# Attention inside a transformer block on one core: value matmuls cut into four pieces, v_op built earlier, one normalisation moved

### Which function is being tuned?

```python
mod = (_silu(L0_c) @ L0_wmod).reshape(B, 6, 1, -1)
sa, ca, ga, sb, cb, gb = (mod[:, i] for i in range(6))
ga = (2 * (ga >= 0) - 1) * jnp.maximum(jnp.abs(ga), 0.25)    # gb in the same way
h = _layernorm(x) * (1 + ca) + sa
q, k, v = (split_heads(h @ W) for W in (Wq, Wk, Wv))          # (4, 16, 512, 8)
qc, kc = q - q.mean(-1, keepdims=True), k - k.mean(-1, keepdims=True)
cov = jnp.einsum('bhsd,bhtd->bhst', qc, kc) / 8
var_comp = q_var[..., :, None] * k_var[..., None, :] / 8      # q_var, k_var: variances with ddof=1
attn = jax.nn.softmax(cov + var_comp, axis=-1)
x = x + ga * (merge_heads(jnp.einsum('bhst,bhtd->bhsd', attn, v)) @ Wo)
h = _layernorm(x) * (1 + cb) + sb
top_vals, top_ids = top_k(h @ router_w.T + router_b, 2); p = softmax(top_vals)
for e in range(8):       # the tokens that chose e, at most 256
    y = (h @ W[e]) * _silu(h @ V[e]) @ W_out[e];  out[tokens] += y * p
x = x + gb * out
```

### Which lines change?

`values` computes its 512 columns in four pieces of 128 and is called behind each of the four key matmuls of a step, with the same waits at its first piece. GpSimd writes the `v_op` of groups 0 and 1 of the next batch before the scatters of the batch that it is at, and those of groups 2 and 3 behind them (all of batch 1 up front). Batch 3 is normalised by four ScalarE activations, with a bias that VectorE computes, where VectorE did it in four operations behind its first row maximum. The two transposes that stood in the place of each pair of query matmuls at the end of the loop (`stay_warm` in `queries`) are left out.

```diff
--- before.py
+++ after.py
@@ -69,6 +69,7 @@
     MAX_ROW = QK_ROWS
     KS = MAX_ROW + 2
     LEAD = PT + 6
+    PV_PIECES = 4
     VAR0 = NPAIR * D
     KVAR = 32
 
@@ -123,6 +124,7 @@
         var_eps = sb("var_eps", [P, NT])
         rstd = sb("rstd", [P, NT])
         root = sb("root", [P, NT])
+        shift1 = sb("shift1", [P, TB])
         hT = sb("hT", [P, 2, S])
         qk = sb("qk", [P, B, 2, S])
         sq = sb("sq", [P, 2, 2, S])
@@ -239,7 +241,7 @@
         s_y = [sem(f"s_y{b}") for b in range(B)]
         s_out = [sem(f"s_out{b}") for b in range(B)]
         dve_step, pool_step = sem("dve_step"), sem("pool_step")
-        wide_ok = sem("wide_ok")
+        wide_ok, shift1_ok = sem("wide_ok"), sem("shift1_ok")
         ident_ok, consts_ok, sums_ok, stack_clear, empty_ok, vop_clear, tok_ok, idx_ok = (
             sem(n) for n in ("ident_ok", "consts_ok", "sums_ok", "stack_clear", "empty_ok", "vop_clear", "tok_ok",
                              "idx_ok"))
@@ -581,16 +583,22 @@
                             bounds_check=SLOTS - 1, oob_is_err=False).then_inc(s_scat[b % 2], 16)
 
             pool.wait_ge(s_clear, 16 * (NEMPTY + NCLEAR))
+            def next_values(b, groups):
+                for g in groups:
+                    pool.wait_ge(pv_mm, ((b - 1) * G + (g + 1)) * TB)
+                    v_operand(b, g)
+
+            next_values(1, range(G))
             for b in range(1, B + 1):
-                if b < B:
-                    for g in range(G):
-                        pool.wait_ge(pv_mm, ((b - 1) * G + (g + 1)) * TB)
-                        v_operand(b, g)
+                if b > 1 and b < B:
+                    next_values(b, range(G - 2, G))
                 if b == 1:
                     split(3)
                 jobs = JOBS[b - 1:b] if b < B else LAST_JOBS
                 tokens(b - 1)
                 for step in (roots, rows, scatter):
+                    if step is scatter and b + 1 < B:
+                        next_values(b + 1, range(G - 2))
                     for job in jobs:
                         step(job)
 
@@ -631,6 +639,15 @@
                                      scale=mod_col[:, 1, b:b + 1]).then_inc(ht_ok, 1)
                 if b <= EARLY:
                     mod_rows(b)
+
+            def norm1(b):
+
+                act.wait_ge(shift1_ok, 1)
+                for t in range(TB):
+                    k = b * TB + t
+                    last = nc.scalar.activation(xn[:, k, :], x_sb[:, k, :], ACT.Identity, bias=shift1[:, t:t + 1],
+                                                scale=rstd[:, k:k + 1])
+                last.then_inc(xn_ok, 1)
 
             modulate(0)
             for b in range(B):
@@ -649,6 +666,7 @@
                     modulate(b + 1)
                 elif b == EARLY:
                     mod_rows(b + 1)
+                    norm1(b + 1)
                 if b == 0 or b >= EARLY:
                     act.wait_ge(v_mm, b + 1)
                     nc.scalar.activation(v_raw[:, b, :, :], ps[:, v_bank(b), :].rearrange("p (t e) -> p t e", e=E), ACT.Copy
@@ -1101,10 +1119,17 @@
                 elif now == (3, 2, 1):
                     carry_round(b - 1)
 
+            def shift(b):
+
+                tiles = slice(b * TB, (b + 1) * TB)
+                dve.wait_ge(rstd_ok, b + 1)
+                nc.vector.scalar_tensor_tensor(shift1[:, :], mv[:, tiles, 0], -1.0, rstd[:, tiles], ALU.mult, ALU.mult
+                                               ).then_inc(shift1_ok, 1)
+
             for n in range(LEAD - 1):
+                if n == 1:
+                    shift(B - 1)
                 row_max(n)
-                if n == 0:
-                    norm1(3)
                 if n == PT:
                     split_low(0)
             for b in range(B):
@@ -1292,8 +1317,6 @@
                 if n >= UNITS * PT:
                     if n == UNITS * PT + 2:
                         pe.wait_ge(max_ok, UNITS * PT)
-                    if n >= UNITS * PT + 2:
-                        stay_warm(2, SPARE_BANK)
                     return
                 u, h, t = n // PT, n // TB % HP, n % TB
                 if n % PT == 0:
@@ -1323,18 +1346,22 @@
                 mm(ps[:, bank, :], k_op[rows, g, h, t * P:(t + 1) * P], q_op[rows, g, h, :],
                    start=True, stop=True).then_inc(key_mm, 1)
 
-            def values(u, g, t):
-
-
-                pe.wait_ge(exp_ok, (u * TB + t + 1) * HU)
-                if t == 0:
-                    pe.wait_ge(vop_ok, u + 1)
-                    if u > 0 and u % 2 == 0:
-                        pe.wait_ge(ot_ok, u // 2)
+            def values(u, g, t, piece):
+
+
+                if piece == 0:
+                    pe.wait_ge(exp_ok, (u * TB + t + 1) * HU)
+                    if t == 0:
+                        pe.wait_ge(vop_ok, u + 1)
+                        if u > 0 and u % 2 == 0:
+                            pe.wait_ge(ot_ok, u // 2)
+                cols = slice(piece * S // PV_PIECES, (piece + 1) * S // PV_PIECES)
                 for h in range(HU):
-                    last = mm(ps[32 * h:32 * h + 32, PV_BANK, :], v_op[:, g, t, h, :], probs[:, t % 2, h, :],
-                              start=(t == 0 and u % 2 == 0), stop=(t == TB - 1 and u % 2 == 1))
-                last.then_inc(pv_mm, 1)
+                    last = mm(ps[32 * h:32 * h + 32, PV_BANK, cols], v_op[:, g, t, h, :], probs[:, t % 2, h, cols],
+                              start=(t == 0 and u % 2 == 0 and piece == 0),
+                              stop=(t == TB - 1 and u % 2 == 1 and piece == PV_PIECES - 1))
+                if piece == PV_PIECES - 1:
+                    last.then_inc(pv_mm, 1)
 
             def maxima(u):
                 pe.wait_ge(max_ok, (u + 1) * PT)
@@ -1418,14 +1445,12 @@
 
                         vu, vg, vt = (u, g, t - 1) if t > 0 else (u - 1, (g - 1) % G, TB - 1)
                         n = (u * TB + t) * 2 + LEAD
-                        keys(u, g, t, 0)
-                        queries(n)
-                        keys(u, g, t, 1)
-                        if vu >= 0:
-                            values(vu, vg, vt)
-                        keys(u, g, t, 2)
-                        queries(n + 1)
-                        keys(u, g, t, 3)
+                        for i in range(HU):
+                            keys(u, g, t, i)
+                            if i % 2 == 0:
+                                queries(n + i // 2)
+                            if vu >= 0:
+                                values(vu, vg, vt, i)
 
                         if t == 1 and u + 1 < UNITS:
                             if g == 0 and b > 0:
@@ -1454,7 +1479,8 @@
                                 pe.wait_ge(logit_ok, b)
                             post_step(JOBS[b - 1], POST[g, t])
 
-            values(UNITS - 1, G - 1, TB - 1)
+            for piece in range(PV_PIECES):
+                values(UNITS - 1, G - 1, TB - 1, piece)
             stay_warm(5, SPARE_BANK)
             pe.wait_ge(attn_ok, UNITS // 2 - 1)
             outputs(UNITS // 2 - 1)
```

### What does the profiler show before the change?

How to read it: one execution, slowest core, us unless ns; L and a number is a source line. 1 busy time by engine, 2 the same in 40 slices (tenths; PEclk the granted TensorE clock), 3 DMA queues, 4 the chain that set the end, 5 groups by cost and what they waited for, 6 DMA issues and landing times.

```text
span 332.2 us, 5159 instructions
## 1 busy us (share of the span) xinstructions
PE 264.0 (79%) x1666; PEld 111.1 (33%) x1666; DVE 230.8 (69%) x489; ACT 179.1 (54%) x353; POOL 135.9 (41%) x173
## 2 busy tenths in 40 slices
PE   5779388988898999994998996898999987999100
PEld 5243133111122222221232221131333876799100
DVE  4985969888889899996699898499231570254135
ACT  2443152677777779775578876478876230232000
POOL 2504919996003804027004007303117466057534
PEclk9798879799999999999799999799999999999755
DMA  7164100066611351103164255100000000401193
GB/s 198 23 199 149 66 0 1 3 217 275 217 54 54 107 164 55 48 18 97 35 213 117 92 177 167 54 1 1 3 1 17 10 6 11 131 34 46 44 275 104
DMA packets 30466, 28.93 MB, mean 87 GB/s; under 512 B 5415, under 2 KB 25318, under 8 KB 30184
## 3 DMA queue, kind: packets, MB, share of 16 engines
q1 hardware_dynamic: 28232, 26.17, 24.9%
q0 software_dynamic: 1536, 2.05, 1.8%
q10 hardware_dynamic: 672, 0.40, 0.4%
HBM read 15.12 MB, written 14.52 MB: 89 GB/s over the span
## 4 chain that ended last, share of the span: by engine, by line
PE 44%; DVE 19%; issue 12%; POOL 8%; ACT 8%; DMA 5%; SPq 2%; POOLq 0%; ACTq 0%; DVEq 0%
PE ps L1335 15%; PE ps L1323 12%; DVE neg_max L869 7%; ACT probs L722 6%; POOL slot_rows L578 4%; PE ps L1308 4%; POOL choice_rows L601 4%; PE ps L1262 3%; DVE xn L808 3%; PE ps L1231 2%; DMA qk<-choice_rows 2%; PE ps L1360 1%; DMA x_sb<-in_L_attn_x 1%; PE ps L1504 1%; SPq L381 1%
## 5 line engine op out<-in xcount | busy, mean ns | idle before, releaser
L869 DVE TENSOR_REDUCE neg_max<-ps 128x2 f32<-128x1024 f32 x128 | 152.3, 1217 | 29.0 <-PE ps L1308 28.5
L722 ACT ACTIVATE probs<-ps 128x512 f32<-128x512 f32 x256 | 139.5, 594 | 56.9 <-PE ps L1323 54.1
L1323 PE MATMUL ps<-q_op,k_op 56*128 56x512 bf16 x256 | 89.7, 391 | 15.6 <-ACT probs L722 13.9
L1308 PE MATMUL ps<-k_op,q_op 54*128 54x512 bf16 x256 | 73.6, 394 | 6.0 <-DVE neg_max L869 5.2
L1335 PE MATMUL ps<-probs,v_op 128*32 128x512 f32 x512 | 70.5, 623 | 8.3 <-POOL v_op L474 6.7
L1323 PEld LDWEIGHTS ps<-q_op,k_op 56*128 56x128 bf16 x256 | 19.9, 93 | 107.9 <-ACT probs L722 86.1
L578 POOL DMA_INDIRECT slot_rows<-routed,dest x32 | 31.7, 991 | 57.6 <-DVE dest L1033 49.4
L1262 PE MATMUL ps<-ident 128*128 128x128 f32 x235 | 32.5, 285 | 4.6 <-DMA slot_rows<-routed,dest 2.3
L1262 PEld LDWEIGHTS ps<-ident 128*128 128x128 f32 x235 | 26.8, 145 | 9.5 <-issue 6.1
L601 POOL DMA_INDIRECT choice_rows<-qk_rest,back x16 | 15.5, 971 | 17.5 <-DVE slot_w L1166 12.6
L543 POOL TENSOR_SCALAR minus_mean<-mv 128x4 f32<-128x4 f32 (+1 forms) x5 | 1.2, 241 | 50.8 <-DVE var_eps L922 50.7
(11 more groups left out here) (168 smaller groups left out, 303.1 us busy)
## 6 DMA issues: line engine op xcount, KB each, us to landing
q_op<-q_stack SPq DMA_DIRECT2D x32, 108.0 KB
k_op<-k_stack SPq DMA_DIRECT2D x32, 108.0 KB
choice_rows<-sq SPq DMA_DIRECT2D x2, 1024.0 KB, 7.0
qk<-choice_rows SPq DMA_DIRECT2D x8, 256.0 KB, 4.4
q_stack<-qk_part SPq DMA_DIRECT2D x4, 384.0 KB, 2.5
k_stack<-qk_part SPq DMA_DIRECT2D x4, 384.0 KB, 2.6
slot_rows<-xn SPq DMA_DIRECT2D x2, 528.0 KB, 3.2
probs<-slot_rows SPq DMA_DIRECT2D x4, 264.0 KB, 3.8
```

What stands on the lines that cost most here:

```text
L722: nc.scalar.activation(probs[:, t % 2, h, :], ps[:, key_bank(n)[0], :], ACT.Exp).then_inc(exp_ok, 1)
L869: nc.vector.tensor_reduce(out=neg_max[:, n // PT % 2, n % PT:QT:PT], in_=ps[:, bank:bank + 2, :], axis=AX.X, op=ALU.max, negate=True).then ...
L1308: last = mm(ps[:, bank + r, :], q_op[rows, u % G, h, t * P:(t + 1) * P], k_op[rows, u % G, h, :], start=True, stop=True)
L1323: mm(ps[:, bank, :], k_op[rows, g, h, t * P:(t + 1) * P], q_op[rows, g, h, :], start=True, stop=True).then_inc(key_mm, 1)
```

### How fast was the old version?

| | |
|---|---|
| median of 3 runs | 335.31 us (333.43 to 347.95) |
| the profiled execution | 334.02 us, span 332.2 us |
| busy | PE 264.0 (79%), DVE 230.8 (69%), ACT 179.1 (54%), POOL 135.9 us (41%) |
| mean granted clock of TensorE | 0.933 |
| chain that ended last | PE 44%, DVE 19%, issue 12%, POOL 8%, ACT 8%, DMA 5% |

### Did it help?

The edit cost 5.1% of the run time.

The changed kernel takes 352.51 us (median of 4 runs, 351.86 to 357.42), the kernel before beside it 336.16 us. The ratio is 1.0508, with a 95% interval of 1.0412 to 1.0605: slower by 5%. Medians are over all runs and ratios leave out those over 1.5% above their kernel's fastest; kernels with the pieces between the keys spread widely from run to run (mean granted clock of a run 0.75 to 0.93), so for those the lowest and the highest run stand beside the median.

What follows compares the result with a forecast made beforehand. The prediction took TensorE to replace VectorE as the loop's limit: 335 us before, plus 16 for the loop, minus 3 for the normalisation, sums to 348. It stated 347 us, range 324 to 358.

Steps and rivals of the forecast that it cites:

- The direction and its cause: Whole kernel: slower by over 2%, chance 0.61, as value pieces between keys take away TensorE's room in the attention loop.
- The size of a step with queries: Attention loop, 57 steps with queries: 3.08 us of TensorE, 3.45 with the rest, TensorE setting the pace.
- the 0.14 us of its start: Value matmuls in the loop: starting a block costs some 0.14 us, and four pieces pay it four times, 1.40 us in all.
- two keys per step lose the neighbour: Key matmuls in the loop: with a piece behind every key, two keys stand alone at 0.31 us each.
- the small work: TensorE's transposes and routing in the loop: about 0.4 us a step on average.
- The late steps: End of the loop, 7 steps without queries: about 2.95 us each; leaving out warming matmuls saves almost nothing, as pieces fill the room.
- The step that counted the removed waits for v_op as nothing: Attention loop: two v_op waits, 6.7 us, go away but bring no further gain, being inside the 201 us that 217 replaces.
- Three us for the normalisation: Start of the kernel: normalising batch 3 on ScalarE takes four VectorE operations of 0.82 us out, 3 us saved.
- the forecast 217: Attention loop: 57 steps at 3.45 us and 7 at about 2.95 make 217 us for 201, 16 more.
- The rival in the prediction: Attention loop: keys arrive evenly, exponentials no longer hold TensorE up (13.9 us), VectorE stays limit, 322 us; faster by over 2%: 0.23.

### Why was the prediction right on the time, and where its steps failed?

**The direction and its cause were right: the pieces between the keys are the whole loss.** The change cut each block of value matmuls into four pieces behind the four keys of a step, built v_op earlier, moved one normalisation to ScalarE and left out the late warming transposes; 348 us were forecast and 352.51 measured. With everything of the change but the pieces the kernel took 317.16 us; with them it takes 352.51, and the kernel before 336. So the pieces cost 35 us, and the other three parts together gain 17 to 19.

**The size of a step with queries was right.** The prediction said that TensorE would take over from VectorE, as a value block in four pieces pays the 0.14 us of its start four times, and two keys per step lose the neighbour with which they overlapped: 3.08 us of TensorE, 3.45 with the small work (about 0.4 more, which would make 3.48). The trace has 3.12 and 3.40 (193.9 us for 57 steps). TensorE's idle time in these steps went from 23.1 to 2.0 us, and still they take longer. Of the 1.04 us that a step gained, four pieces, 1.43 us, for a block of 1.00 are 0.43, and two keys that stand alone are 0.63; a group of a key and two queries took 0.53, as much as before with a second key in it. These shares come from the distances; no run takes them apart. The starts can be read from the two clock levels, the changed kernel's lone key and piece at half the clock and the block of the kernel before behind its long wait for v_op:

```profile
251.22 0.60 PE L1346 MATMUL ps<-q_op,k_op 56*128 56x512 bf16 x1
251.75 0.65 PE L1360 MATMUL ps<-probs,v_op 128*32 128x128 f32 x8
252.34 0.60 PE L1346 MATMUL ps<-q_op,k_op 56*128 56x512 bf16 x1
```

```profile
209.12 1.94 PE L1335 MATMUL ps<-probs,v_op 128*32 128x512 f32 x8 [3.10 <-POOL v_op L474]
210.99 0.61 PE L1323 MATMUL ps<-q_op,k_op 56*128 56x512 bf16 x1
```

A lone key takes 0.32 us at the full clock and 0.54 at half, a piece 0.36 and 0.59, a block 1.00 and 1.87. What doubles, 0.22, 0.23 and 0.87 us, is by this estimate work of the array; the rest, 0.10, 0.13 and 0.13, is there at either clock. So a start is 0.13 us, near the 0.14 of the prediction, and is paid four times for once. A step changes kind between keys or queries and values eight times where it did so twice. That the size of the matmuls isn't the cause was shown with the same four pieces back to back in the old place: 1.01 us for the 1.00 of the block, and 338.0 us for the kernel, 4 us more than before and not 35. The Trainium skill, "TensorEngine Tiling (Array Packing)", Key Properties, says that changing the tiling mode, not just the tile, drains the engine. The traces agree: keys (half the rows, all columns) and values (all rows, a quarter of the columns) are two such modes, and the 0.10 to 0.13 us come with each change and not between pieces in a row.

**The late steps, those at the end of the loop without queries, were forecast at 2.95 us each, and that failed.** The seven took 33.6 us, 4.8 each. At 250.7 us, 1 us behind the routing matmuls of 8 columns, the granted clock fell from 2.4 to 1.2 GHz and stayed there to the end of the loop; a key and a piece then took 1.12 us for 0.68. By these two distances the 24.0 us would have been 14.6 at the full clock, so by this estimate the clock cost 9.4. The other 24.2 us are 3.5 a step: four keys and four pieces take 2.72, so what stands beside them, transposes and routing, takes 0.7 a step. The 2.95 came without a sum. The late transposes are not enough to hold the clock: with them put back beside the pieces, the kernel took 360.6 to 397.8 us and, where it was profiled, was at half the clock in the late steps too; left out beside the undivided block, the clock stayed full and the kernel gained 4.0 us (329.78 for 333.82).

**The step that counted the removed waits for v_op as nothing, since a loop bound by TensorE can't be paid for them, failed.** With the pieces in place and v_op built late again, the kernel took 364.3 to 416.7 us, 12 us or more above the changed kernel. In the profiled execution, of 416.7 us, TensorE waited for it once, 1.4 us, and 2 us behind the wait the clock fell to half for 177 us. With the pieces and nothing else of the change, the kernel took 402.6 us (367.8 to 404.0). Without pieces, the early v_op is worth 5 to 8 us; that is a difference between runs (326.66 less the 4.0 of the warming, and 336.19 less 7.2 and 4.0, against 317.16), not a run of its own.

**Three us for the normalisation was too small; it was 7.2.** The four VectorE operations took 6.12 us there, not 4 x 0.82, TensorE stood still for 5.04 us, and ran at half the clock when it came back. With nothing changed but this move to ScalarE, the kernel took 326.66 us for 333.82.

That the sum came so near, 348 for 352.5, is partly luck. The loop took 227.5 us for the forecast 217, 10.5 more, and the start gave back 5.6 more than the forecast 3 (8.6 us, 1.9 of them before the first query matmul). Within the loop the steps with queries took 3 us less than forecast and the late ones 13 more.

**The rival in the prediction** (pieces without a gap of their own, VectorE stays the limit, 322 us) fails at its first condition. Its limit and its time are near those of the kernel with the block and the rest of the change, where VectorE is busy for 152.1 of 166.8 us in the steps with queries and the time is 317; but there too the exponentials still hold TensorE up, for 14.7 us before the keys.

### What carries over to other kernels?

Idle time of an engine is no room for interleaving if each change of kind, and each matmul that loses its neighbour, takes it up: measure the distance from start to start across each change, and multiply by the number of changes, before a block is cut. Pair what overlaps, and keep the rest in one block. When a bundle of changes comes out slower, take its parts out one at a time: three of the four here were gains of 4 to 8 us (one of them known only by difference), hidden under one loss of 35. And a loop that TensorE fills with small matmuls of changing kind has a second risk, a clock that falls and stays down for long; look at the granted clock by stretch, and over several runs.

### What did the runs show of the hardware that wasn't expected?

The granted clock stays at half for long in a loop that never idles. In a loop with the pieces between the keys it fell to 0.50 in each of the four kernels profiled, six times in all, for 24.0, 24.3, 25.7, 58.3, 88.5 and 177.0 us, with TensorE busy for all but 0.1 us of each; four of the six lasted to the end of the loop. The Trainium skill, "TensorE: Matmul & The Clock Gate", Part 1, has the gate set by how busy the engine has been recently. By the profile's busy time this doesn't hold here: 176.90 us busy of 177.00 at half the clock. The kernel before, with the block, loses the clock too behind its 3.10 us wait for v_op at 209 us, and has it back 3.4 us later; TensorE went on in the loop's usual mix with the block.

Each fall came 0.7 to 2.3 us behind a stretch of 1.0 to 1.5 us in which TensorE waited for v_op or did the routing matmuls of 8 columns. The changed kernel, around 250 us (timeline):

```profile
248.69 1.06 PE L1400 MATMUL ps<-rwT,h2T 128*128 128x8 f32 x8
...
250.68 0.61 PE L1360 MATMUL ps<-probs,v_op 128*32 128x128 f32 x8
```

The same matmuls at 137 and 193 us brought no fall in that execution. The clock came back inside a loop of pieces twice, at 194 us in the kernel with the pieces alone and, in the changed kernel with the late warming put back, here:

```profile
198.90 2.08 PE L1389 MATMUL ps<-wo_ga,attnT 128*128 128x128 f32 x8
...
201.87 0.43 PE L1362 MATMUL ps<-probs,v_op 128*32 128x128 f32 x8
```

Both times it was right behind the output projection, 2.08 us of matmuls that use all rows and columns. But three other projections of the same 2.08 us brought nothing back: at 257.57 us in the kernel with the pieces alone, and at 182.51 and 277.34 in the changed kernel with v_op built late. The last of them:

```profile
277.34 2.08 PE L1381 MATMUL ps<-wo_ga,attnT 128*128 128x128 f32 x8
...
280.31 0.65 PE L1354 MATMUL ps<-probs,v_op 128*32 128x128 f32 x8
```

So the projection is not enough. In these traces the loop of pieces alone never raised the clock again and did not always keep it; why was not isolated and stays open.
